# Reordering the loads, the NF4 scales and the scan projections in the first two layers of an eight-layer stack

### What is the reference?

```python
# layer 1
query, key = ctx @ Wq.T + bq, ctx @ Wk.T + bk
x += mix of x by softmax(query @ key.T)          # after layernorm(x)
# layer 2: w -> 4 bits with block scales -> w
scalers_1 = max(abs(blocks), axis=1)             # blocks of 64
centered = scalers_1 - scalers_1.mean()
qf = 256.0 / (2.0 * max(abs(superblocks of centered)))
q_scalers = clip(round(sb * qf), -128, 127)
idx = argmin(abs(blocks / scalers_1 - NF4))
w = NF4[idx] * (q_scalers / qf + scaler_mean)
x += (silu(h @ w1.T) * (h @ w2.T)) @ w3.T        # h = layernorm(x)
# layer 5 (scan), made from ctx only
u = silu(conv(ctx @ in_proj_w.T) + conv_b)
dt_lo, B, C = split(u @ x_proj_w.T)
delta = softplus(dt_lo @ dt_proj_w.T + dt_proj_b)
```

### Which lines change?

The loads of layer 2's weights and of the scan's weights wait until x has landed, and the scan's weights go ahead of the NF4 weights. All block maxima stand in layer 1 between the two parts of VectorE's normalisation. The 11 small steps of the super-block scales stand in layer 1 too, after the third `divide`, and the first three terms after the fourth. In layer 2 the scan's `tensor_x` and all four `tensor_dt` go among the first matrix's terms. Five of the 11 series steps go among the terms of the second and third matrix; six are left in the loop over hidden chunks.

```diff
     def scalar(self, act, between=None):
...
+        if between is not None:
+            between(act)
         for t in range(NH):
             act.wait_ge(self.var_ready, t + 1 + self.past["var_ready"])
@@ ContextAttention.tensor
         self.norm.wait(pe)
+        self.following.tensor_sums(pe)
@@ ContextAttention.vector
-        self.norm.vector(dve)
+        self.norm.vector(dve, between=self.following.vector_absmax)
...
         row_max(0)
         row_max(1)
         divide(0)
-        self.beside(dve, 0)
         row_max(2)
         divide(1)
-        self.beside(dve, 1)
         add(0)
         row_max(3)
         divide(2)
-        self.beside(dve, 2)
+        self.following.vector_scales(dve)
         add(1)
         divide(3)
-        self.beside(dve, 3)
+        self.following.vector_terms(dve, 0, 0, self.following.RING)
         add(2)
         add(3)
@@ NF4FFN.sync_load
+        self.scan.sync_load(sp)
         sp.dma_start(self.raw[:, :, :], self.c.dram["nf_w"]).then_inc(self.loaded, 16)
-        self.scan.sync_load(sp)
@@ NF4FFN.tensor
         self.norm.tensor_mean(pe)
-        terms(0, 0, 5)
+        self.scan.tensor_x(pe)
+        terms(0, 0, 4)
+        pe.wait_ge(self.prep, self.MATS + 3)
+        self.scan.tensor_x_read(pe)
         self.norm.tensor_var(pe)
-        terms(0, 5, self.STEPS)
+        self.scan.tensor_dt(pe, 0)
+        terms(0, 4, 9)
+        self.scan.tensor_dt(pe, 1)
+        terms(0, 9, 12)
+        self.scan.tensor_dt(pe, 2)
+        terms(0, 12, self.STEPS)
+        self.scan.tensor_dt(pe, 3)
         self.norm.wait(pe)
-        pe.wait_ge(self.prep, self.MATS + 3)
-        self.scan.tensor_x(pe)
-        terms(1, 0, 8)
-        self.scan.tensor_dt(pe, 0)
-        self.scan.tensor_dt(pe, 1)
-        terms(1, 8, self.STEPS)
-        self.scan.tensor_dt(pe, 2)
-        self.scan.tensor_dt(pe, 3)
+        terms(1, 0, self.STEPS)
@@ NF4FFN.scalar
-        self.norm.scalar(act)
+        self.norm.scalar(act, between=self.scan.scalar_x)
         self.parts.scalar(act)
-        self.scan.scalar_x(act)
@@ NF4FFN.vector
         self.ready(dve)
-        dve.wait_ge(self.prep, steps[0])
-        terms(0, 0, 3)
         self.norm.vector_centre(dve)
-        terms(0, 3, 6)
-        super_scales()
-        terms(0, 6, 9)
+        terms(0, self.RING, 8)
         self.norm.vector_end(dve)
-        terms(0, 9, self.STEPS)
+        terms(0, 8, self.STEPS)
+        self.parts.vector(dve)
         terms(1, 0, 3)
-        self.parts.vector(dve)
         code(0)
-        terms(1, 3, self.STEPS)
+        terms(1, 3, 9)
+        self.scan.vector_series(dve, range(0, 1))
+        terms(1, 9, self.STEPS)
         terms(2, 0, 3)
         code(1)
-        terms(2, 3, self.STEPS)
+        terms(2, 3, 6)
+        self.scan.vector_series(dve, range(1, 2))
+        terms(2, 6, 9)
+        self.scan.vector_series(dve, range(2, 3))
+        terms(2, 9, 12)
+        self.scan.vector_series(dve, range(3, 4))
+        terms(2, 12, self.STEPS)
+        self.scan.vector_series(dve, range(4, 5))
         code(2)
-        n, series = 0, self.scan.SERIES_STEPS
+        n, begun, series = 0, 5, self.scan.SERIES_STEPS - 5
...
-                self.scan.vector_series(dve, range(series * (n - 1) // (2 * self.CH), series * n // (2 * self.CH)))
+                self.scan.vector_series(dve, range(begun + series * (n - 1) // (2 * self.CH), begun + series * n // (2 * self.CH)))
@@ the stack
-        scan2 = Scan(c, "s2", lambda eng: None, (6, 7, 0, 1), (3, 7), (3, 7, 3, 7), y=over_parts)
+        scan2 = Scan(c, "s2", lambda eng: None, (6, 7, 0, 1), (7, 3), (7, 7, 7, 7), y=over_parts)
...
             sp.dma_start(c.x[:, :, :], dram["x"]).then_inc(c.x_loaded, 16)
+            sp.wait_ge(c.x_loaded, 16)
             layers[1].sync_load(sp)
```

More of the change, by code:

```diff
@@ L135, in tensor_var, with scalar @@
             mm.then_inc(self.var_ready, 1)
-    def scalar(self, act):
+    def scalar(self, act, between=None):
         c = self.c
@@ L192, in __init__ @@
         self.c, self.ready, self.x_added = core, ready, x_added
-        self.beside = lambda dve, b: None
-        self.guest = None
+        self.guest, self.following = None, None
         c = core
@@ L482, in tensor_dt, with tensor_x_read @@
                   start=True, stop=True).then_inc(self.dt_ready, 1)
+    def tensor_x_read(self, pe):
+        pe.wait_ge(self.dbl_copied, 2 + self.past["dbl_copied"])
     def tensor_end(self, pe):
@@ L2115, in sync, with tensor_sums @@
         self.scan.sync_rows(sp)
+    def tensor_sums(self, pe):
+        pe.wait_ge(self.prep, self.MATS + 1)
+        pe.matmul(self.c.bank[2][0:self.SUPERS, 0:self.MATS], self.c.ones_1[:, 0:self.SUPERS], self.rowsum[:, :],
+                  start=True, stop=True).then_inc(self.sums_ready, 1)
     def tensor(self, pe):
@@ L2147, in tensor @@
         self.ready(pe)
-        pe.wait_ge(self.prep, self.MATS + 1)
-        pe.matmul(c.bank[7][0:self.SUPERS, 0:self.MATS], c.ones_1[:, 0:self.SUPERS], self.rowsum[:, :],
-                  start=True, stop=True).then_inc(self.sums_ready, 1)
         self.scan.tensor_in_read(pe)
         self.norm.tensor_mean(pe)
-        terms(0, 0, 5)
+        self.scan.tensor_x(pe)
+        terms(0, 0, 4)
+        pe.wait_ge(self.prep, self.MATS + 3)
+        self.scan.tensor_x_read(pe)
         self.norm.tensor_var(pe)
-        terms(0, 5, self.STEPS)
-        self.norm.wait(pe)
-        pe.wait_ge(self.prep, self.MATS + 3)
-        self.scan.tensor_x(pe)
-        terms(1, 0, 8)
-        self.scan.tensor_dt(pe, 0)
-        self.scan.tensor_dt(pe, 1)
-        terms(1, 8, self.STEPS)
-        self.scan.tensor_dt(pe, 2)
-        self.scan.tensor_dt(pe, 3)
+        self.scan.tensor_dt(pe, 0)
[5 more added lines that the diff above has]
+        self.scan.tensor_dt(pe, 3)
+        self.norm.wait(pe)
+        terms(1, 0, self.STEPS)
         pe.wait_ge(self.coded_ready, len(self.CUTS))
@@ L2258, in scalar, with vector_absmax, vector_scales @@
         hidden_high(self.CH - 1)
-    def vector_absmax(self, dve, b):
+    def vector_absmax(self, dve):
         M = self.MATS
[L2263 to L2266, removed]
+        dve.wait_ge(self.loaded, 16)
+        for m in range(M):
+            dve.tensor_reduce(self.absmax[:, m, :], self.raw[:, m, :].rearrange("p (s b) -> p s b", b=self.BLOCK),
                               AX.X, ALU.max, apply_absolute_value=True).then_inc(self.prep, 1)
[L2268 to L2273, removed]
+        dve.wait_ge(self.prep, M)
+        dve.tensor_reduce(self.rowsum[:, :], self.absmax[:, :, :], AX.X, ALU.add).then_inc(self.prep, 1)
+        dve.reciprocal(self.inv_absmax[:, :, :], self.absmax[:, :, :]).then_inc(self.prep, 1)
+    def vector_scales(self, dve):
         c, M, S, B = self.c, self.MATS, self.SUPERS, self.SUPER
@@ L2283, in vector @@
         over = lambda ap: ap[:, :].unsqueeze(2).broadcast_to([S, M, B])
[L2285 to L2300, removed]
@@ L2302, in vector @@
-        table = nf4_steps()
-        def terms(m, first, last):
[L2305 to L2313, removed]
+        dve.wait_ge(self.sums_ready, 1)
@@ new lines, in vector_scales @@
+        dve.wait_ge(self.bounced, 32)
+        step(dve.tensor_scalar(self.mean[:, :], c.bank[2][0:S, 0:M], 1.0 / (P * self.BLOCKS), None, ALU.mult))
+        step(dve.tensor_tensor(by_mat(self.centred), by_mat(self.supers), over(self.mean), ALU.subtract))
+        step(dve.tensor_reduce(self.s_absmax[:, :], by_mat(self.centred), AX.X, ALU.max, apply_absolute_value=True))
+        step(dve.reciprocal(self.inv_s[:, :], self.s_absmax[:, :]))
+        step(dve.tensor_scalar(self.qf[:, :], self.inv_s[:, :], 128.0, None, ALU.mult))
@@ new lines, in vector_scales @@
+        step(dve.reciprocal(self.inv_qf[:, :], self.qf[:, :]))
+        step(dve.tensor_tensor(by_mat(self.coarse), by_mat(self.centred), over(self.qf), ALU.mult))
+        step(dve.tensor_scalar(self.rounded[:, :], self.coarse[:, :], 1.5 * 2.0 ** 23, -1.5 * 2.0 ** 23, ALU.add, ALU.add))
+        step(dve.tensor_scalar(self.rounded[:, :], self.rounded[:, :], -128.0, 127.0, ALU.max, ALU.min))
+        step(dve.tensor_tensor(by_mat(self.scale_q), by_mat(self.rounded), over(self.inv_qf), ALU.mult))
@@ new lines, in vector_scales, with vector_terms @@
+        step(dve.tensor_tensor(by_mat(self.scale), by_mat(self.scale_q), over(self.mean), ALU.add))
+    def vector_terms(self, dve, m, first, last):
+        table = nf4_steps()
+        for i in range(first, last):
+            n = m * self.STEPS + i
+            if i == 0:
+                dve.wait_ge(self.scaled, m + 1)
+            if n >= self.RING:
+                dve.wait_ge(self.term_added, n - self.RING + 1)
+            above, rise = table[i]
+            dve.tensor_scalar(self.term[n % self.RING][:, :], self.raw[:, m, :], above, rise,
+                              ALU.is_gt, ALU.mult).then_inc(self.term_ready, 1)
@@ L2315, in code, with vector @@
+    def vector(self, dve):
+        c = self.c
```

(5 more changed lines are left out.)

### What did one profiled run look like?

The page is one execution under the profiler, slowest core; times in us unless marked ns, Lnnn a source line. Parts: engine busy times, 40 slices in busy tenths (PEclk is TensorE's granted clock), DMA queues, the critical chain, the costliest instruction groups (busy, mean ns, idle before and its releaser), DMA issues.

```text
span 1474.8 us, 16162 instructions
## 1 busy us (share of the span) xinstructions
PE 1266.2 (86%) x5469; PEld 907.5 (62%) x5469; DVE 1019.6 (69%) x1223; ACT 760.1 (52%) x1652; POOL 545.9 (37%) x314
## 2 busy tenths in 40 slices
PE   8897578999999997869758999999997799998565
PEld 4454266767676664358427777777765688886232
DVE  3769689888989883139749999999953433334544
ACT  3452467777767673433255666666633333332542
POOL 1205435454535330147315433344303455553000
PEclk9999779999999999879889999999996899998886
DMA  2000221212112101033021212222102443440000
GB/s 95 4 4 0 93 68 50 68 50 68 60 59 73 46 11 42 4 88 100 18 107 62 87 64 74 86 86 86 37 0 80 123 114 112 112 115 27 0 11 18
DMA packets 36325, 88.75 MB, mean 60 GB/s; under 512 B 6448, under 2 KB 12224, under 8 KB 35875
## 3 DMA queue, kind: packets, MB, share of 16 engines
q1 hardware_dynamic: 36259, 87.90, 19.2%
HBM read 86.38 MB, written 1.50 MB: 60 GB/s over the span
## 4 chain that ended last, share of the span: by engine, by line
PE 72%; DVE 13%; ACT 7%; issue 4%; DMA 2%; POOL 2%; SPq 0%; DVEq 0%; ACTq 0%; POOLq 0%
PE bank L1645 12%; PE bank L1662 7%; PE bank L846 6%; PE bank L1192 5%; PE bank L826 4%; PE bank L1259 4%; PE bank L856 4%; PE bank L786 4%; PE bank L1205 3%; PE bank L133 2%; PE bank L458 2%; PE bank L818 2%; PE bank L836 2%; PE bank L1247 2%; PE bank L1219 2%
## 5 line engine op out<-in xcount | busy, mean ns | idle before, releaser
L582 POOL TENSOR_TENSOR arena<-arena 128x1024 f32<-128x1024 f32 x64 | 181.7, 2841 | 259.3 <-DVE arena L589 246.8
L589 DVE TENSOR_TENSOR_SCAN arena<-arena 128x1024 f32<-128x1024 f32 x64 | 160.1, 2501 | 3.6 <-POOL arena L582 2.4
L1838 POOL TENSOR_TENSOR arena<-arena 128x512 f32<-128x512 f32 x68 | 95.6, 1411 | 88.9 <-DVE arena L1788 50.3
L596 DVE TENSOR_TENSOR arena<-arena 128x1024 f32<-128x1024 f32 x64 | 123.1, 1924 | 0.1
L1645 PE MATMUL bank<-h_high,w_high 128*128 128x512 f32 x272 | 109.0, 401 | 12.5 <-POOL w_low L1813 12.5
L1773 DVE TENSOR_TENSOR hidden_low<-arena,hidden_high 128x512 fp32r<-128x512 f32 x68 | 55.1, 846 | 89.8 <-ACT hidden_high L1708 89.5
L900 ACT ACTIVATE arena<-bank,arena 128x256 f32<-128x256 f32 x128 | 70.4, 566 | 76.3 <-DVE arena L983 76.3
L1645 PE MATMUL bank<-h_low,w_high 128*128 128x512 f32 x272 | 108.3, 398 | 0.0
L1645 PE MATMUL bank<-h_high,w_low 128*128 128x512 f32 x272 | 107.9, 397 | 0.0
L1788 DVE TENSOR_TENSOR arena<-arena,bank 128x512 f32<-128x512 f32 x68 | 46.1, 686 | 82.5 <-PE bank L1645 80.5
L846 PE MATMUL bank<-arena 128*128 128x256 f32 x256 | 85.5, 508 | 3.4 <-DVE arena L999 2.7
(11 more groups left out here) (286 smaller groups left out, 3456.0 us busy)
## 6 DMA issues: line engine op xcount, KB each, us to landing
arena<-s_bc_dram SPq DMA_DIRECT2D x32, 1024.0 KB, 5.5
arena<-in_l2e_w_dram SPq DMA_DIRECT2D x25, 256.0 KB, 3.5
arena<-in_l_w_dram SPq DMA_DIRECT2D x16, 384.0 KB, 3.1
arena<-l2e_share_dram SPq DMA_DIRECT2D x22, 256.0 KB, 3.9
arena<-l1e_share_dram SPq DMA_DIRECT2D x18, 256.0 KB, 4.1
arena<-in_l_qk_dram SPq DMA_DIRECT2D x16, 256.0 KB, 5.8
arena<-in_l2e_w_dram SPq DMA_DIRECT2D x25, 128.0 KB, 3.2
arena<-in_l1e_w_dram SPq DMA_DIRECT2D x9, 256.0 KB, 3.8
```

What stands on the lines that cost most here:

```text
L582: pool.tensor_tensor(self.fed[e][:, :], self.du[:, e, :], self.bc[n % 2][:, 0, :], ALU.mult).then_inc(self.fed_ready, 1)
L589: dve.tensor_tensor_scan(self.state[e][:, :], self.decay[e][:, :, :].rearrange("p b l -> p (b l)"), self.fed[e][:, :], 0.0, ALU.mult, ALU. ...
L596: eng.tensor_tensor(self.state[e][:, :], self.state[e][:, :], self.bc[n % 2][:, 1, :], ALU.mult).then_inc(self.weighed_ready, 1)
L1838: pool.tensor_tensor(self.hidden[:, t, :], self.gated[:, t, :], self.row_share[s][:, half(t)], ALU.mult).then_inc(self.hidden_ready, 1)
```

### How long did it take before?

| | us |
|---|---|
| median of 3 runs (1462.96 to 1477.86) | 1465.73 |
| the profiled execution | 1476.62 |
| its span | 1474.8 |
| layer 1 ends (last add into x) | 50.0 |
| up products of layer 2 begin | 99.05 |
| layer 2 ends (last add into x) | 150.0 |

### What happened to the run time?

Slower: a run takes 1.1% more time than it did.

The changed kernel takes 1485.53 us, the median of 4 runs (1480.74 to 1496.61), against 1471.56 us for the kernel before, now of 4 runs. The ratio is 1.0112 with a 95% interval of [1.0056, 1.0168]: slower by 1.1%.

A forecast was written before the change was run, and what follows sets the result against it. TensorE was taken to set the pace while codes are made, and to wait for a GpSimd pair in the loop. 7.5 us lost minus 8.5 us gained, layer 1 even, gave 1464 us, 1455 to 1472 us (8 in 10).

The forecast's parts named there:

- code stretch 7.5 us longer: Layer 2 while codes are made: five series steps come in, the stretch ends 7.5 us later, 2.5 us saving included.
- loop 8.5 us shorter: Layer 2's loop over hidden chunks and its end: 4.5 us from five chunks plus 4 us at the end.
- layer 1 even: Layer 1: about 1 us gained at the start, 1 us lost to scales and terms between the last adds.
- Layer 2 was forecast to end 1 us earlier: The sum up to layer 2's end: 7.5 us lost minus 8.5 us gained, so 1 us faster.
- The start gains about 1 us: Start of layer 1: the scan's weights compete with less, gaining about 1 us.
- The scales between the last adds: End of layer 1: scales and terms between the last adds cost 1 us.
- 10 us for the series: Code stretch: five series steps of 2.36 us each, 11.8 us, come late, so most of it shows.
- 2.5 us of waits saved: Code stretch: starting with terms ready and scales done takes about 2.5 us out of TensorE's waits.
- 4.5 us of the chunks: Loop over hidden chunks: a shorter GpSimd pair gives 0.9 us for each of five chunks, 4.5 us.
- 4 us of the series step there: End of layer 2: the 3.90 us series step before the last hidden half leaves the path, 4 us.
- Half of the contention gone: Hidden-chunk loop: half of 1.96 us contention with the series goes, taking the GpSimd pair from 3.92 to about 3.0 us.
- The other side: Loop stays at 7.31 us, GpSimd not relieved; code-stretch waits lower TensorE's clock for first up products: 1471 us; slower by over 1%: 0.04.

The follow-up runs named there:

- the second trace with four parts put back: Changed kernel with loads as before, ScalarE's two copies first, all series steps in the loop, scales behind layer 2's centring, run again: ratio to before 1.0015 [0.9993, 1.0037].

### Why was the prediction wrong?

I predicted 1464 us, no change within 1%, from a code stretch 7.5 us longer, a loop 8.5 us shorter and layer 1 even. The changed kernel took 1485.53 us against 1471.56 us, a ratio of 1.0112 [1.0056, 1.0168].

**The main cause.** Four things were put where TensorE then waited or had more to wait for: the scan's loads, the scales, the series steps and the scan's projections. Together they end layer 2 at 161.8 us instead of 150.0 us. TensorE does the same work up to there; it is idle 5.8 us longer and busy 6.0 us longer, and about 5 us of the busy time is a lower clock, which stands behind waits. Layer 2 was forecast to end 1 us earlier and ends 11.8 us later; of this miss of 12.8 us layer 1 makes 6.6 us, the code stretch 5.6 us and the loop 0.5 us. With the loads, series and projections put back and the scales behind layer 2's centring (left of the change are the block maxima and the first terms in layer 1) layer 2 ended at 148.0 us and the ratio was 0.9986 [0.9965, 1.0006]. No single one of those tried alone carries it: with the loads or the series put back alone the ratio stayed at 1.0092 and 1.0081, and with only ScalarE's copies for the projections moved forward at 1.0087. The scales and the projections were put back only on top of the others, so their price in the changed kernel by itself is not shown.

**Layer 1, forecast as even, cost 6.6 us.** This step failed twice.
- "The start gains about 1 us, since the scan's weights compete with less." The queue's own wait for x was overlooked: the first scan load went out at 9.59 us instead of 3.10 us, and TensorE waited 4.70 us for the taps instead of 1.75 us. With the loads issued at once, layer 1 ended 3.8 us earlier.
- The scales between the last adds were priced at 1 us. With them moved behind layer 2's centring, layer 1 ended 2.0 us earlier. In four of the five traces that have the scales there, the third mix or the one after it ran partly or wholly at the lower clock and took 3.12 to 3.78 us, against 1.97 to 1.99 us in the kernel before.

**The code stretch, forecast at +7.5 us, cost 13.1 us.** The forecast was 10 us for the series less 2.5 us of waits saved by ready terms and scales. The series part was too high, if anything: with the loads, scales and ScalarE's copies put right, the stretch took 59.7 us with the series among the terms and 52.1 us without, 7.6 us. What failed is the saving, which turned into a cost. Those 52.1 us without the series are still 3.0 us more than the 49.1 us before (2.3 us of it at a low clock), and the stretch fell to 48.0 us only when the projections went back among the second matrix's terms. The last 2.5 us (62.2 against 59.7) are the changed kernel's own low clock (about 2 us) and its wait of 0.55 us for the PSUM bank that ScalarE frees late.
Of the two waits for terms in the kernel before, 1.12 and 1.54 us, the first went, and with the projections back in their place the stretch was 1.1 us shorter than before, not 2.5 us. The wait of 1.54 us is in the changed kernel as it was: VectorE makes h in 2.35 us in front of the ninth term, and a ring of three terms covers 1.8 us of TensorE's work (3 times 0.61). Ready scales have nothing to do with it. With the delta projections (8 rows of the array) behind that wait, nine matmuls of terms took 3.1 to 3.7 us in seven traces of eight, instead of 1.96 us.

**The loop, forecast at -8.5 us, gained 8.0 us.** This step held in direction and sum, with parts near their terms: 4.1 us against the 4.5 us of the chunks, and 3.5 us behind the last GpSimd pair against the 4 us of the series step there. How it was worked out did not hold. Half of the contention gone is 3.4 us for the pair by the prediction's own numbers (halfway from 3.92 to twice 1.47), and the 3.0 us that it used is nearly all of it gone. The runs showed all of it gone and more: the pair fell from 3.92 to 2.55 us, below twice the 1.47 us of the other layer, and a chunk from 7.31 to 5.94 us. But only three steps from pair to pair gained these 1.37 us, not five chunks, so the close sum is partly luck. With all series steps back in the loop it took 49.4 to 50.6 us again. The Trainium skill (SBUF — State Buffer, SBUF: two separate sides) says that VectorE instructions with two SBUF inputs and GpSimd instructions hold a shared port pair as "an exclusive lock, not a bandwidth split". The rows agree in direction: with the series step in GpSimd's pause the VectorE pair took 2.35 us instead of 3.44 us and the GpSimd pair 1.37 us less than before.

**The other side** that I had named, 1471 us, was that GpSimd is not relieved and that waits in the code stretch lower the clock of the first up products. GpSimd was relieved. The first up products run at the lower clock in both kernels, about ten of them before and six in the changed one, so that price is no difference. The clock was paid in the code stretch and in layer 1, where nothing had been put for it.

**What stays open.** What the clock costs in one execution varies: behind the same wait of 1.54 us it was low for about 4 us in four traces and for 11 to 18 us in three, and in one of the eight traces with the projections early it did not fall there. That the waits make it fall is not shown: it was read from what stands before each fall, and not tried by a run that changes a wait alone. The net price of the series placement, 1 to 4 us, lies within the measurements' spread.

### What carries over to other kernels?

Work moved into a stretch that is bound by another engine is free only up to the buffers between the two: count what the ring holds in time (here 1.8 us) and compare it with the longest instruction that is put between two of its entries. A wait put into the queue that issues loads delays every load behind it, so price it by the earliest consumer of each. Where TensorE's clock is seen low behind waits, price a new wait together with the work right behind it, and judge such a change by undoing its parts together, since single parts undone gave back little here.

### What did the runs show of the hardware that was not expected?

The same wait has different consequences. A wait of 1.54 us followed by dense terms of 128 rows left the clock at 1.00 in three traces (the kernel before twice, and the kernel with the projections put back on top of the loads, scales and series). Followed by a delta projection of 8 rows it was followed by a low clock in seven of eight traces, for example 0.57 in the changed kernel, 0.52 with the loads put back and 0.54 in the second trace with four parts put back, in this line of its stretches.

```profile
69.60:73.30 3.70, 3.70 (x11) 1.27 (x10) 1.05 (x2) 2.58 (x3) 0.00 (x0) 0.54 0.00 0
```

What the clock looks at was not tried, and what stands ahead of the wait differs between the two groups too; the rows show only that the length of the wait alone doesn't decide it. The wait before the scan's first product says the same: behind 2.50, 2.93 and 3.14 us (three traces with the loads put back) its 8 matmuls took 3.65 us, the time of a full clock, and behind 2.96 us (the changed kernel with only ScalarE's copies moved) 5.25 us. The Trainium skill (TensorE: Matmul & The Clock Gate, HAM oscillation) describes a clock that falls in kernels with repeated waits between short bursts of matmuls. The falls of this case stand behind single waits of 1.5 to 4.7 us, and there too the time lost is in the work behind the wait: 1.1 to 1.7 us for the first nine term matmuls, about as much as the wait.
